# The second pair's sums stored one turn later, and another order of GpSimd's work in a turn

## The edit

- The second pair's sums are stored at half step 1 of the next turn; the first pair's at half step 7 in place of 6. The store at the first pair turn's step 1 writes zeros to a spare slot, so the DRAM tensor has one slot more and every slot's number goes up by one; the last store stands behind the pair turns.
- GpSimd does the four row sums and both pairs' additions first, and the layer-1 rows last in the turn, in all turns.
- The counts waited for follow, and PE waits once more for layer-1 rows that it reads.

```diff
--- before.py
+++ after.py
@@ -101,7 +101,7 @@
         psum = ctx.enter_context(nc.psum_tensor("psum", [P, 8, 512], F32))
         x1_dram = nc.dram_tensor("x1_rows", [NS, P, SUP * D], F32, kind="Internal").ap()
         wh_dram = nc.dram_tensor("wh_rows", [NS, P, SUP * D], F32, kind="Internal").ap()
-        partial_dram = nc.dram_tensor("partial_sums", [NE, P, SUP * 2 * DE], F32, kind="Internal").ap()
+        partial_dram = nc.dram_tensor("partial_sums", [NE + 1, P, SUP * 2 * DE], F32, kind="Internal").ap()
         s_dram = nc.dram_tensor("s_row", [1, N], F32, kind="Internal").ap()
         waited = {e.engine: sem(f"waited_{n}") for n, e in
                   (("act", nc.scalar), ("dve", nc.vector), ("pe", nc.tensor), ("pool", nc.gpsimd))}
@@ -257,7 +257,7 @@
 
 
         SIGN_AT, SPREAD_AT, SPLIT_AT = ((0, 1), (2, 3)), (0, 4), (2, 5)
-        MULTIPLY_AT, COPY_AT, STORE_AT, ADD_AT = ((3, 4), (6, 7)), (4, 7), (6, 8), (2, 3)
+        MULTIPLY_AT, COPY_AT, STORE_AT, ADD_AT = ((3, 4), (6, 7)), (4, 7), (7, 1), (2, 3)
 
         def first(turn):
             return isinstance(turn, int) and turn == 0
@@ -674,6 +674,7 @@
                     u = sup * 2 + j
                     if half == 0:
                         pe.wait_ge(pair_copied, done(u))
+                        pe.wait_ge(g_built, done(CT // SUP))
                         wait_apart(pe, pair_masks, u + 1)
                     for t in range(half * HC, (half + 1) * HC):
                         for b in range(2):
@@ -828,7 +829,7 @@
 
                 def store_pair(sup, j):
                     act.wait_ge(pair_added, done(sup * 2 + j + 1))
-                    act.dma_start(partial_dram[sup][:, j * 4 * DE:(j + 1) * 4 * DE],
+                    act.dma_start(partial_dram[sup + 1][:, j * 4 * DE:(j + 1) * 4 * DE],
                                   pair_sums.rearrange("p n d -> p (n d)")).then_inc(pair_stored, 16)
 
                 def body(turn, pairs=()):
@@ -862,7 +863,6 @@
                         elif r == 5:
                             take_exps(sup)
                         pair_steps(pairs, r)
-                    pair_steps(pairs, 2 * NB)
 
                 def pair_copies(pairs, r):
                     for n, (sup, j) in enumerate(pairs):
@@ -875,14 +875,18 @@
                             if r == SIGN_AT[n][half]:
                                 sign_pair(pairs, n, half)
                         if r == STORE_AT[n]:
-                            store_pair(sup, j)
+                            store_pair(sup - j, j)
 
                 for stage, k in ((0, 0), (1, 0), (0, 1)):
                     norm_early(stage, k)
                 evacuate(0, 0)
                 for stage, k in ((2, 0), (1, 1), (3, 0)):
                     norm_early(stage, k)
-                turns(act, body)
+                def between():
+
+                    store_pair(NE - 1, 1)
+
+                turns(act, body, between)
                 store_x1(NS - 1)
                 signs(act, 0, 0, 3, 1)
                 root(NS - 1)
@@ -902,7 +906,7 @@
                 link = chain.link
                 pool.sem_inc(sum_added, HEAD)
                 pool.sem_inc(g_built, HEAD)
-                pool.sem_inc(pair_added, HEAD)
+                nc.gpsimd.memset(pair_sums, 0.0).then_inc(pair_added, HEAD)
 
                 link(nc.gpsimd.memset(pack4[:, :], 0.0))
                 for k in range(4):
@@ -979,7 +983,7 @@
                     nc.gpsimd.tensor_tensor(pair_acc[:, :, 1, :], pair_acc[:, :, 1, :], pair_acc[:, :, 2, :], ALU.add
                                             ).then_inc(pair_chain, 1)
                     wait_apart(pool, pair_chain, u + 1)
-                    wait_apart(pool, pair_stored, u * 16 + 16)
+                    wait_apart(pool, pair_stored, u * 16 + 32)
                     nc.gpsimd.tensor_tensor(pair_sums, pair_acc[:, :, 0, :], pair_acc[:, :, 1, :], ALU.add
                                             ).then_inc(pair_added, 1)
 
@@ -990,7 +994,7 @@
 
                 def between():
 
-                    pool.wait_ge(pair_stored, 2 * NE * 16 + 16)
+                    pool.wait_ge(pair_stored, 2 * NE * 16 + 32)
 
                 LINKS = 3 + 2 * NB + 5
                 count = [0]
@@ -1004,8 +1008,8 @@
                     for r in range(NB):
                         add_sum(turn, r)
                         add_pairs(pairs, r)
-                        if r == (3 if last_turn(turn) else 2) and not first(turn):
-                            build(turn - 1)
+                    if not first(turn):
+                        build(turn - 1)
                     if first(turn):
                         count[0] = chain.n
 
@@ -1045,7 +1049,7 @@
                         sp.dma_start(x1_back[:, par], x1_sups[s]).then_inc(x1_in[par], 16)
 
                     def load_partial(s, par):
-                        sp.dma_start(partial_back[:, par], partial_dram[s]).then_inc(partial_in[par], 16)
+                        sp.dma_start(partial_back[:, par], partial_dram[s + 1]).then_inc(partial_in[par], 16)
 
                     def rows(s, par, lo, more=True, partial=False):
                         if more:
```

## The program it belongs to

```python
h = relu(layernorm(x));  x = x + (adj == 1) @ h + h            # layer 0
h = relu(layernorm(x));  wh = h @ weight_w                      # layer 1
e = leaky_relu((wh @ a_src)[:, None] + (wh @ a_dst)[None, :], 0.01)
attention = softmax(where(adj > 0, e, -1e9), axis=1)
x = x + attention @ wh + bias
```

## Where the time went without the edit

| | before |
|---|---|
| time, median of 3 (range) | 1481.63 us (1478.43 to 1486.0) |
| the profiled execution | 1481.88 us, span 1480.1 us |
| busy share: PE, DVE, ScalarE, GpSimd | 85%, 77%, 58%, 25% |
| pair turns, 474 to 532 us: PE, DVE, ScalarE, GpSimd busy | 45.65, 44.52, 24.18, 22.90 of 58 us |
| the same stretch: adjacency traffic, DMA share | 303 GB/s, 0.81 |
| a turn without pairs, 764 to 820 us: traffic, DMA share | 404 GB/s, 1.01 |

### One profiled run, no edit

The page is one execution under the profiler, slowest core; times in us unless marked ns, Lnnn a source line. Parts: engine busy times, 40 slices in busy tenths (PEclk is TensorE's granted clock), DMA queues, the critical chain, the costliest instruction groups (busy, mean ns, idle before and its releaser), DMA issues. The chain is left out here.

```text
span 1480.1 us, 43307 instructions
## 1 busy us (share of the span) xinstructions
PE 1264.7 (85%) x16613; PEld 1218.5 (82%) x16613; DVE 1146.1 (77%) x2248; ACT 857.1 (58%) x1519; POOL 368.3 (25%) x485
## 2 busy tenths in 40 slices
PE   0677887869779769779778799999999999999997
PEld 0677777868778669769767799999999999999997
DVE  7888888978788678788799666777787766676664
ACT  3222222533543534534212688999989999898992
POOL 3225454254154153253354220000000000000000
PEclk9899999989899889889899899999999999999999
DMA  7799999989789779888999201000010000000000
GB/s 251 296 388 399 417 390 401 354 315 344 283 329 350 259 299 341 304 322 326 351 399 417 84 5 52 23 21 21 21 35 17 9 8 16 16 16 16 2 8 10
DMA packets 77457, 293.06 MB, mean 198 GB/s; under 512 B 31264, under 2 KB 41504, under 8 KB 44592
## 3 DMA queue, kind: packets, MB, share of 16 engines
q1 hardware_dynamic: 55456, 283.17, 50.4%
q10 hardware_dynamic: 21904, 8.51, 2.1%
HBM read 283.20 MB, written 8.45 MB: 197 GB/s over the span
## 5 line engine op out<-in xcount | busy, mean ns | idle before, releaser
L360 PE MATMUL psum<-gparts,arena 128*128 128x195 bf16 x7168 | 620.3, 248 | 9.6 <-issue 9.6
L360 PEld LDWEIGHTS psum<-gparts,arena 128*128 128x128 fp8e4 x7168 | 617.5, 98 | 12.1 <-issue 10.9
L309 ACT ACTIVATE arena<-arena,d_col 128x512 int8<-128x512 f32 x896 | 554.2, 709 | 50.3 <-DVE arena L341 47.9
L640 PE MATMUL psum<-arena 128*128 128x192 bf16 x4096 | 411.3, 266 | 69.9 <-DVE arena L458 63.9
L640 PEld LDWEIGHTS psum<-arena 128*128 128x128 fp8e4 x4096 | 377.3, 106 | 81.6 <-issue 73.5
L446 DVE TENSOR_SCALAR arena<-arena 128x2048 fp8e4<-128x2048 int32 x256 | 327.0, 1308 | 41.8 <-DMA arena<-adj 36.1
L769 ACT ACTIVATE arena<-psum 128x512 uint16<-128x512 f32 x128 | 75.7, 592 | 294.0 <-PE psum L626 212.7
L626 PEld LDWEIGHTS psum<-pack,arena 128*128 128x128 fp8e4 x4096 | 115.9, 96 | 123.0 <-issue 121.4
L626 PE MATMUL psum<-pack,arena 128*128 128x16 bf16 x4096 | 122.1, 169 | 109.9 <-DVE arena L446 109.5
L458 DVE TENSOR_SCALAR arena<-arena 128x512 uint16<-128x512 uint16 x512 | 157.2, 369 | 40.5 <-ACT arena L769 40.5
L341 DVE TENSOR_TENSOR arena<-arena 128x2048 uint16<-128x2048 uint16 x112 | 139.2, 1243 | 51.3 <-ACT arena L309 45.1
(11 more groups left out here) (107 smaller groups left out, 732.2 us busy)
## 6 DMA issues: line engine op xcount, KB each, us to landing
arena<-adj SPq DMA_DIRECT2D x256, 1024.0 KB, 7.9
arena<-s_row SPq DMA_DIRECT2D x16, 256.0 KB, 3.3
partial_sums<-gparts ACTq DMA_DIRECT2D x16, 130.0 KB, 8.0
arena<-partial_sums SPq DMA_DIRECT2D x8, 260.0 KB, 2.7
arena<-x ACTq DMA_DIRECT2D x16, 128.0 KB, 18.1
x_rows<-arena ACTq DMA_DIRECT2D x16, 128.0 KB, 6.9
wh_rows<-arena ACTq DMA_DIRECT2D x16, 128.0 KB, 13.1
gparts<-s_row SPq DMA_DIRECT2D x16, 128.0 KB, 4.4
```

Source lines behind the costliest of these rows:

```text
L309: last = nc.scalar.activation(sign[:, h % 2, k, :], s_rows[:, par, :], ACT.Sign, bias=d_col[:, t:t + 1])
L360: last = nc.tensor.matmul(psum[:, 4 * par + b, g * 3 * DE:(g + 1) * 3 * DE], m[:, slot, (h % 2) * HC + k, b * P:(b + 1) * P].bitcast(FP8), ...
L640: last = nc.tensor.matmul(psum[:, bank, 0:3 * D], m8[:, t, :], h_parts[:, tt, :, :].rearrange("p c d -> p (c d)"), start=(tt == 0), stop=( ...
```

## Measured

New time over old: 0.9834, so faster.

| | before | after |
|---|---|---|
| time, median of 4 (range) | 1483.01 us (1478.43 to 1486.0) | 1456.27 us (1454.22 to 1459.2) |
| span of the profiled execution | 1480.1 us | 1457.4 us |
| ratio, 95% interval | | 0.9834 (0.9804 to 0.9865) |

A forecast was written before the change was run, and what follows sets the result against it. Pair turns 5 to 12 were taken as bound by ScalarE's wait for the second pair's sums, other turns by adjacency transfers. Removing 79.9 - 8 x 6.8 = 25.5 us from 1481.6 gave 1456 us, range 1443 to 1467.

The forecast's parts named there:

- the one named: End of turns 5 to 12: ScalarE waits for the second pair's sums before storing them, next evacuation behind; 79.9 us.
- The term that was wrong: Each of eight pair turns keeps a 6.8 us gap from row-sum copy to PE's pack; 79.9 - 8 x 6.8 = 25.5 us.
- all engines stood still in it, so I count it whole: Pair turns' ends: the 25.5 us of ScalarE's wait that goes was counted fully as time gained.
- move the layer-1 rows into GpSimd's idle time: GpSimd, turn's end: late rows delay the next turn's first row sum to about 27 us; ScalarE needs it about 41 us.
- the step that the other turns don't change: Turns without pairs: limited by the adjacency transfers, so they don't change; nor does the layer-1 phase.
- The store at half step 1 was to meet no new wait: Next turn's start: store about 18 us behind the row-sum copy, when even late sums are ready; no new wait.
- The slower case that was named: Late layer-1 rows (10 us) delay row sums past ScalarE's third copy, 2 us in fifteen turns; about 1500 us; slower 0.03.

## Review

### Why the prediction was right, and where its sum was not

- **The forecast and its place.** The forecast was 1456 us, a gain of 25.5 us, all in the eight turns that carry pairs; 1456.27 us was measured, and 1452.83 us in a second set of runs. The main cause is the one named: ScalarE works in program order, and its store of the second pair's sums, the last thing of a turn, waited for GpSimd with the next evacuation behind it. With the store's place changed alone the kernel took 1448.76 us beside 1481.58 us. Those waits fell from 79.9 to 10.0 us, DVE's idle behind the evacuation from 40.5 to 7.3 us, and that difference, 33.2 us, is close to the time gained, 32.8 us.
- **The term that was wrong.** The sum was 79.9 - 8 x 6.8 = 25.5 us: of each of ScalarE's eight waits it left 6.8 us standing, as the time until PE's pack (PE's multiplication that packs the mask bits) that the evacuation needs. The pack read for it, at 481.29 us, was not the one that the evacuation needed. The timeline of PE before has both:

```profile
474.99 1.01 PE L626 MATMUL psum<-pack,arena 128*128 128x16 bf16 x32
...
481.29 0.94 PE L626 MATMUL psum<-pack,arena 128*128 128x16 bf16 x32 [2.38 <-DVE arena L446]
```

  The first of them, done at 476.0, is the one; the second belongs to the next half step. After the change the evacuation follows ScalarE's copy by 0.93 us. So 71.0 us of ScalarE's wait went, not 25.5. That "all engines stood still in it, so I count it whole" was wrong for the same reason: of the 12.5 us that ScalarE waited, DVE still worked until 481.1 and PE until 482.2 us, and each was idle for only 7.4. The better price was DVE's own idle time ahead of its unpack of the evacuated bits, 40.5 us in the whole trace, less the 7 that stay at the last pair turn's end. A second buffer for the sums in the kernel before agrees: ScalarE's waits fell by 15.0 us, DVE's idle by 11.1, the time by 10.4. The price is good to some microseconds only. It compares one trace with a median (the traced executions themselves gained 37.2 us with the store's place alone and 5.1 with the second buffer), and other waits of DVE move as well: with GpSimd's order alone DVE's idle ahead of the unpack grew by 28.4 us and its wait for the adjacency by 22.0, the time by 35.5.
- **What the number owes to luck.** The price read from DVE's idle time gives 33 us. The forecast came out almost exact because the wrong subtraction met a cost that had not been counted: after the change the eight turns with pairs took 31.1 us less, but the six plain turns 5.8 us more, and DVE waited 59.7 us for the adjacency in place of 36.1.
- **GpSimd's order.** It was to move the layer-1 rows into GpSimd's idle time at no cost to other turns. With the store's place already changed, late rows in all turns bring no gain. The changed kernel had ratios of 0.9834 and 0.9812, the store's place alone 0.9796 and 0.9776, and with the rows late only in the turns that carry pairs 0.9772. The intervals overlap, so a cost of some 3 to 5 us is likely and not proved by time. Steadier are the turns 1 to 4: 174.5 to 175.8 us in the three traces with the rows late there, 171.2 to 173.7 us in the five with them early. So the step that the other turns don't change failed by about 2.7 us in 172. The turns 13 and 14 don't separate the two so well: 85.1 to 86.3 us with late rows and 82.6 to 84.1 with early ones, but 86.0 where the rows were late only in the turns with pairs. In that kernel the turns with pairs were the shortest of all, 407.2 us beside 415.3 and 415.2 with the store's place alone; whether late rows help there is open, as it is one trace and the times, 1445.52 and 1448.76 us, lie within their intervals.
- **The order without the store's move makes it slower**: 1517.13 us beside 1481.58 us, ratio 1.0196. It had been expected to help, as the pair's additions no longer stand behind the layer-1 rows. But they then waited for the first pair's store from the same buffer, 54.9 us in 7 turns (17.7 us in 4 before), and ScalarE behind them.
- **The store at half step 1 was to meet no new wait.** Right for the evacuations: none waited for the pair's sums any more but the one at the end of turn 12. But the reserve is gone. The store was estimated some 18 us behind the row-sum copy, with the sums ready after 11.5 as before; in a turn of the trace after, it was issued 13.4 us behind that copy (at 432.95 us) and the sums were ready only 0.2 us earlier (at 432.8 us), as the second pair's addition had waited 10.54 us for the first pair's store. The wait that did appear is another: 16.3 us in seven turns, for the fourth row sum, ahead of ScalarE's signs.
- **The slower case that was named**, late row sums that hold ScalarE's third copy, did not come: ScalarE's copies of the row sums have PE as their only releaser (142.5 us after, 142.4 before). Its own terms, fifteen turns at 2 us on top of 1481.6, also add up to 1512 us and not to the 1500 given.
- **Contention of DVE and GpSimd.** The groups of DVE from 88 to 258 us, before and after; line 487 is the square of the layer norm, whose two inputs lie in SBUF:

```profile
L487 DVE TENSOR_TENSOR arena<-arena 128x256 f32<-128x256 f32 x4 | 1.7, 425 | 0.1
```

```profile
L487 DVE TENSOR_TENSOR arena<-arena 128x256 f32<-128x256 f32 x4 | 2.8, 692 | 0.1
```

  With the layer-1 rows late they run on GpSimd beside it, and it takes 692 ns in place of 425: three of the four squares, each beside an instruction of GpSimd, took 0.77 to 0.79 us, and the first, with GpSimd idle, 0.43. The unpack took 343 ns in place of 372 in the same stretch. The Trainium skill, "SBUF — State Buffer", section "Who interferes with whom", says that a DVE instruction with two inputs in SBUF contends with a GpSimd instruction that reads SBUF. The trace agrees for the square. The cost is small: over the whole trace the 16 squares took 608 ns each in place of 432, 2.8 us in all, and the unpacks got faster.
- **Left open.** Why the late rows raise DVE's wait for the adjacency in turns 1 to 4 (21.9 to 23.3 us in the three traces with late rows there, 14.7 to 17.1 in the other five), and why the first pair's store needs up to 20.3 us when it is issued right behind a load of x. The Trainium skill, "DMA: Bandwidth & Descriptors", section "Issuing engines are not separate DMA queues", says that transfers started by ScalarE, SyncE or GpSimd interleave on the same 16 DMA engines. That would fit both; no run here separated them. Nor was the part of TensorE's clock in the gain separated: over the turns with pairs (258 to 711 us before, 258 to 686 after) the mean granted clock was 0.91 before and 0.93 after, while PE's busy time there hardly changed (368.1 and 368.7 us).

### What to carry to other kernels

Where an engine works in program order, try issuing a store one stage later than its data are made, behind work that others wait for; here seven of eight waits for the data then left the evacuations' way. Price such a wait by the idle time of the engine that limits the stage, not by the wait of the engine that stands in it, and expect that price to be good to a few microseconds. Before subtracting a rest, count which instance of the releasing instruction the waiting one needs. Try the parts of a change alone: here one part gave the whole gain, and the other made the kernel 2% slower when it stood alone.

### What the runs showed that was not expected

- The store of the pair's sums (130 KB) has a median from issue to landing of 7 to 8 us. Issued 1.55 us behind a load of x (128 KB, median 18.6 us), with GpSimd's order alone changed, it let GpSimd's addition go 15.1 to 20.3 us after its own issue in seven turns; issued 9.1 us behind that load, with the store's place alone changed, 8.5 to 10.8 us after it in all eight. Counted from the issue of the load of x, these are 16.7 to 21.9 and 17.6 to 19.9 us: in these turns the store lands at about the time at which the load does. It is no rule: in four turns of the kernel before it had landed within 16 us of the load's issue.
- Where engines stood still for 7 to 10 us, PE's next 32 products took 4.8 us in place of 2.8, in the kernel before (at 489.62 and 476.11 us). From 484 to 493 us, with PE idle until 489.6, the granted clock was 0.50, the lower of its two levels (1.2 GHz); from 470 to 476 us it was 1.00. The mean granted clock of the whole execution was 0.94 before, 0.95 after, and 0.923 with the order alone, which has the longest stops.
